# The written orders of five engines in a pipelined vision-tower kernel: one order exchanged for another

## The edit

Every engine's `step` is written in another order. The calls, their instructions and their waits stay; some calls are also written one step earlier or later, with the index s shifted to match. On GpSimd, counted from an image's rotation 0, `row_operators` moves from behind rotation 7 to behind rotation 2 of the next image, `image_rstd` from behind rotation 4 to behind rotation 5, and `add_bias` from behind rotation 0 to behind rotation 7 of the image before.

For ScalarE, TensorE and VectorE the diff is cut to the new lists: a "..." at the head of each stands for all of its lines that are taken out (the list of `step` in the kernel above has them).

```diff
@@ -383,18 +383,18 @@
         sp.dma_start(out[s - 2, 1 + t * P:1 + (t + 1) * P, :], h2[:, hp, t, :]).then_inc(out_done[hp], 16)
 def step(s):
+    rotate(s - 1, 3)
+    rotate(s - 1, 4)
+    load(s + 1)
+    rotate(s - 1, 5)
+    rotate(s - 1, 6)
+    rotate(s - 1, 7)
+    store(s - 3, 1)
+    rotate(s, 0)
+    rotate(s, 1)
     rotate(s, 2)
-    store(s - 3, 1)
-    rotate(s, 3)
-    rotate(s, 4)
-    load(s + 2)
     move(s)
-    rotate(s, 5)
-    rotate(s, 6)
     store(s - 2, 0)
-    rotate(s, 7)
-    rotate(s + 1, 0)
-    rotate(s + 1, 1)
 for s in range(-4, IMAGES + 6):
     step(s)
@@ -474,18 +474,18 @@
 pool.wait_ge(prep_done, 1)
 def step(s):
-    rotate(s, 4)
-    image_rstd(s + 1)
-    rotate(s, 5)
-    rotate(s, 6)
-    rotate(s, 7)
-    row_operators(s + 2)
     rotate(s + 1, 0)
-    add_bias(s + 1)
     rotate(s + 1, 1)
     rotate(s + 1, 2)
+    row_operators(s + 2)
     token_rstd(s)
     rotate(s + 1, 3)
+    rotate(s + 1, 4)
+    rotate(s + 1, 5)
+    image_rstd(s + 2)
+    rotate(s + 1, 6)
+    rotate(s + 1, 7)
+    add_bias(s + 2)
 for s in range(-4, IMAGES + 6):
     step(s)
@@ -618,66 +618,66 @@
     ins.then_inc(turned_copied, 1)
 act.wait_ge(prep_done, 1)
 def step(s):
...
+    weights_hi(s - 1, 15)
     exps(s, 1)
     exps(s, 2)
+    to_rotate(s + 1, 1)
     weights_hi(s, 0)
+    round_inner(s - 1, 1)
+    to_rotate(s + 1, 2)
+    inner_out(s - 1, 1)
     weights_hi(s, 1)
+    exps(s, 3)
     weights_hi(s, 2)
     attended_hi(s - 1, 3)
     exps(s, 4)
     weights_hi(s, 3)
     exps(s, 5)
+    to_rotate(s + 1, 3)
+    exps(s, 6)
     weights_hi(s, 4)
     exps(s, 7)
+    to_rotate(s + 1, 4)
     weights_hi(s, 5)
     coarse_out(s + 2)
     round_tokens(s)
     tokens_out(s)
     weights_hi(s, 6)
+    to_rotate(s + 1, 5)
+    attended_hi(s, 0)
     tanh(s, 0)
+    exps(s, 8)
     weights_hi(s, 7)
+    to_rotate(s + 1, 6)
     tanh(s, 1)
     exps(s, 9)
     weights_hi(s, 8)
+    to_rotate(s + 1, 7)
+    weights_hi(s, 9)
     exps(s, 10)
+    exps(s, 11)
+    values_hi(s + 1, 0)
+    exps(s, 12)
+    weights_hi(s, 10)
     tanh(s, 2)
+    attended_hi(s, 1)
+    values_hi(s + 1, 1)
     round_inner(s, 0)
     exps(s, 13)
     weights_hi(s, 11)
+    values_hi(s + 1, 2)
+    weights_hi(s, 12)
     inner_out(s, 0)
+    values_hi(s + 1, 3)
+    weights_hi(s, 13)
+    exps(s, 14)
+    tanh(s, 3)
+    input_hi(s + 2)
+    weights_hi(s, 14)
+    exps(s, 15)
+    attended_hi(s, 2)
+    exps(s + 1, 0)
+    to_rotate(s + 2, 0)
@@ -951,77 +951,77 @@
     ins.then_inc(q2t_ready, 1)
 def step(s):
+    scores(s - 1, 3)
+    down(s - 2, 1)
+    out_transposes(s - 2, 3)
+    values(s - 1, 0)
+    values(s - 1, 1)
+    attention_out(s - 1, 0)
+    transposes(s - 1, 3)
+    attention_out(s - 1, 1)
+    attention_out(s - 1, 2)
+    project(s, 3)
+    transposes(s - 1, 4)
+    transposes(s - 1, 5)
+    values(s - 1, 2)
+    values(s - 1, 3)
+    project(s, 4)
+    coarse(s + 1)
+    scores(s - 1, 4)
+    synthesise(s + 1)
+    transposes(s - 1, 6)
+    turn_tokens(s - 1)
+    values(s - 1, 4)
+    values(s - 1, 5)
+    out_transposes(s - 1, 0)
+    project(s, 5)
+    scores(s - 1, 5)
+    gate_up(s - 1, 0)
+    transposes(s - 1, 7)
+    project(s, 6)
+    transposes(s - 1, 8)
+    gate_up(s - 1, 1)
+    values(s - 1, 6)
+    project(s, 7)
+    transposes(s - 1, 9)
+    values(s - 1, 7)
+    scores(s - 1, 6)
+    project_v(s, 0)
+    transposes(s - 1, 10)
+    values(s - 1, 8)
+    gate_up(s - 1, 2)
+    out_transposes(s - 1, 1)
+    project_v(s, 1)
+    scores(s - 1, 7)
+    values(s - 1, 9)
+    transposes(s - 1, 11)
+    project_v(s, 2)
     turn_inner(s - 1, 0)
...
     transposes(s - 1, 12)
     values(s - 1, 10)
     transposes(s - 1, 13)
     values(s - 1, 11)
+    project_v(s, 3)
+    scores(s, 0)
     gate_up(s - 1, 3)
+    turn_input(s + 1)
     values(s - 1, 12)
     transposes(s - 1, 14)
+    out_transposes(s - 1, 2)
+    values(s - 1, 13)
     scores(s, 1)
+    project(s + 1, 0)
+    transposes(s - 1, 15)
     down(s - 1, 0)
     values(s - 1, 14)
+    project(s + 1, 1)
     transposes(s, 0)
+    scores(s, 2)
+    project(s + 1, 2)
     transposes(s, 1)
+    turn_inner(s - 1, 1)
+    transposes(s, 2)
     values(s - 1, 15)
@@ -1389,74 +1389,74 @@
         inner_scale(e, t)
 def step(s):
+    image_out(s - 1)
+    evict_scores(s - 3, 8)
+    evict_scores(s - 3, 9)
+    weights_lo(s - 3, 6)
+    image_stats(s - 1)
+    evict_scores(s - 3, 10)
+    attended_lo(s - 3, 0)
+    gate(s - 3, 0)
+    gate_up(s - 3, 0)
+    evict_scores(s - 3, 11)
+    weights_lo(s - 3, 7)
+    inner_peak(s - 3, 0)
+    reciprocals(s - 3, 1)
+    gate(s - 3, 1)
+    weights_lo(s - 3, 8)
+    gate_up(s - 3, 1)
+    normalise(s - 3, 1)
+    evict_scores(s - 3, 12)
+    weights_lo(s - 3, 9)
+    evict_scores(s - 3, 13)
+    reciprocals(s - 3, 2)
+    values_lo(s - 2, 0)
+    inner_peak(s - 3, 1)
+    gate(s - 3, 2)
+    weights_lo(s - 3, 10)
+    values_lo(s - 2, 1)
+    evict_scores(s - 3, 14)
+    gate_up(s - 3, 2)
+    attended_lo(s - 3, 1)
+    weights_lo(s - 3, 11)
+    values_lo(s - 2, 2)
+    evict_scores(s - 3, 15)
+    normalise_image(s - 1)
+    normalise(s - 3, 2)
+    values_lo(s - 2, 3)
+    weights_lo(s - 3, 12)
+    weights_lo(s - 3, 13)
+    evict_scores(s - 2, 0)
+    evict_scores(s - 2, 1)
+    input_lo(s - 1)
+    gate(s - 3, 3)
+    weights_lo(s - 3, 14)
+    gate_up(s - 3, 3)
+    attended_lo(s - 3, 2)
+    evict_scores(s - 2, 2)
     inner_peak(s - 3, 2)
...
     evict_scores(s - 2, 3)
     inner_peak(s - 3, 3)
+    weights_lo(s - 3, 15)
+    evict_scores(s - 2, 4)
     weights_lo(s - 2, 0)
+    reciprocals(s - 3, 3)
+    evict_scores(s - 2, 5)
     normalise(s - 3, 3)
     weights_lo(s - 2, 1)
     output(s - 3, 0)
+    output(s - 3, 1)
     weights_lo(s - 2, 2)
+    attended_lo(s - 3, 3)
+    evict_scores(s - 2, 6)
     reciprocals(s - 2, 0)
+    evict_scores(s - 2, 7)
     weights_lo(s - 2, 3)
+    residual(s - 2)
     weights_lo(s - 2, 4)
+    token_scales(s - 2)
     normalise(s - 2, 0)
     weights_lo(s - 2, 5)
```

More of the change, by code:

```diff
@@ L620, in step @@
             def step(s):
[L621 to L630, removed]
+                weights_hi(s - 1, 15)
                 exps(s, 1)
-                weights_hi(s - 1, 15)
                 exps(s, 2)
+                to_rotate(s + 1, 1)
                 weights_hi(s, 0)
-                to_rotate(s + 1, 0)
+                round_inner(s - 1, 1)
+                to_rotate(s + 1, 2)
+                inner_out(s - 1, 1)
                 weights_hi(s, 1)
-                round_inner(s - 1, 1)
-                to_rotate(s + 1, 1)
+                exps(s, 3)
                 weights_hi(s, 2)
-                inner_out(s - 1, 1)
                 attended_hi(s - 1, 3)
-                exps(s, 3)
                 exps(s, 4)
                 weights_hi(s, 3)
-                to_rotate(s + 1, 2)
                 exps(s, 5)
+                to_rotate(s + 1, 3)
+                exps(s, 6)
                 weights_hi(s, 4)
-                exps(s, 6)
                 exps(s, 7)
-                to_rotate(s + 1, 3)
+                to_rotate(s + 1, 4)
                 weights_hi(s, 5)
                 coarse_out(s + 2)
-                to_rotate(s + 1, 4)
                 round_tokens(s)
@@ L656, in step @@
                 weights_hi(s, 6)
+                to_rotate(s + 1, 5)
+                attended_hi(s, 0)
                 tanh(s, 0)
-                attended_hi(s, 0)
-                to_rotate(s + 1, 5)
+                exps(s, 8)
                 weights_hi(s, 7)
-                exps(s, 8)
+                to_rotate(s + 1, 6)
                 tanh(s, 1)
-                to_rotate(s + 1, 6)
                 exps(s, 9)
                 weights_hi(s, 8)
+                to_rotate(s + 1, 7)
+                weights_hi(s, 9)
                 exps(s, 10)
-                to_rotate(s + 1, 7)
+                exps(s, 11)
+                values_hi(s + 1, 0)
+                exps(s, 12)
+                weights_hi(s, 10)
                 tanh(s, 2)
-                weights_hi(s, 9)
+                attended_hi(s, 1)
+                values_hi(s + 1, 1)
                 round_inner(s, 0)
[L671 to L676, removed]
                 exps(s, 13)
                 weights_hi(s, 11)
+                values_hi(s + 1, 2)
+                weights_hi(s, 12)
                 inner_out(s, 0)
-                weights_hi(s, 12)
+                values_hi(s + 1, 3)
[8 more added lines that the diff above has]
+                to_rotate(s + 2, 0)
             for s in range(-4, IMAGES + 6):
@@ L954, in step @@
+                transposes(s - 1, 11)
+                project_v(s, 2)
                 turn_inner(s - 1, 0)
[L955 to L958, removed]
                 transposes(s - 1, 12)
                 values(s - 1, 10)
-                scores(s - 1, 7)
-                project_v(s, 2)
                 transposes(s - 1, 13)
                 values(s - 1, 11)
+                project_v(s, 3)
```

(47 more changed lines are left out.)

## What the kernel has to compute

```python
h = wavelet_tokens(x)                    # Haar analysis, gated bands, synthesis
h = concatenate([cls_tok, h])            # 257 tokens
h = h + attention(layernorm(h))          # 16 heads of 64, rope on q and k, linear bias, causal
h = h + ffn(layernorm(h))                # ternary weights, 8-bit rounded activations, silu(gate) * up, down

# attention
q = q * cos + rotate_half(q) * sin       # k alike
scores = q @ k.T / sqrt(192) + alibi; scores[causal == 0] = -1e9
out = softmax(scores) @ v                # then w_out
```

## The kernel as it stood

| | |
|---|---|
| median of 3 runs | 1881.06 us (1880.7 to 1882.88) |
| the profiled execution | 1886.03 us, span 1883.9 us |
| busy, share of the span | PE 90%, DVE 80%, ACT 72%, POOL 61% |
| chain that ended last | PE 55%, DVE 20%, POOL 9%, issue 5% |
| POOL busy in all | 1154.8 us, of it 8.22 us in the first 150 us |
| the rotations' three operations on POOL, busy | 344.3 us (cos, L455), 326.8 us (sin, L459), 332.2 us (add, L463) |
| granted TensorE clock of the execution | 0.957 of full speed |

### Its profile

How to read it: one execution, slowest core, us unless ns; L and a number is a source line. 1 busy time by engine, 2 the same in 40 slices (tenths; PEclk the granted TensorE clock), 3 DMA queues, 4 the chain that set the end, 5 groups by cost and what they waited for, 6 DMA issues and landing times.

```text
span 1883.9 us, 49300 instructions
## 1 busy us (share of the span) xinstructions
PE 1694.6 (90%) x16742; PEld 1283.8 (68%) x16742; DVE 1503.2 (80%) x4964; ACT 1350.1 (72%) x3808; POOL 1154.8 (61%) x1291
## 2 busy tenths in 40 slices
PE   2846899999999999999999999999999999999975
PEld 1733577777777777777776777777777777767752
DVE  2271788888898888888888988888888888898874
ACT  0112677788887878777878878788877878877862
POOL 0007666666667777666666677777666666666600
PEclk7866899999999999999999999999999999999996
DMA  8402222212222222222212222222222222222200
GB/s 231 163 6 57 57 52 51 56 47 60 56 59 55 63 63 63 62 55 56 53 51 58 57 58 57 63 63 63 64 57 55 55 50 56 56 56 52 61 7 12
DMA packets 98075, 113.76 MB, mean 60 GB/s; under 512 B 22721, under 2 KB 60066, under 8 KB 97570
## 3 DMA queue, kind: packets, MB, share of 16 engines
q1 hardware_dynamic: 97826, 110.61, 22.5%
HBM read 26.62 MB, written 8.42 MB: 19 GB/s over the span
## 4 chain that ended last, share of the span: by engine, by line
PE 55%; DVE 20%; POOL 9%; issue 5%; SPq 4%; ACT 4%; DMA 3%; DVEq 0%; POOLq 0%; ACTq 0%
PE bank L691 26%; PE bank L797 6%; PE bank L930 5%; PE bank L786 4%; PE bank L784 3%; DVE arena L1216 3%; POOL arena L463 3%; POOL rot L459 3%; DMA rot<-rq 3%; DVE xn L1361 3%; PE bank L941 2%; PE bank L808 2%; SPq L353 2%; POOL arena L455 2%; PE bank L725 2%
## 5 line engine op out<-in xcount | busy, mean ns | idle before, releaser
L455 POOL TENSOR_TENSOR arena<-rq,cos 128x256 f32<-128x256 f32 (+1 forms) x384 | 344.3, 911 | 291.9 <-ACT rq L497 291.9
L506 ACT ACTIVATE arena<-arena,nm 128x129 f32<-128x129 f32 (+1 forms) x1024 | 455.3, 454 | 27.9 <-DVE nm L1216 27.8
L459 POOL TENSOR_TENSOR rot<-rot,sin 128x512 f32<-128x512 f32 x256 | 326.8, 1277 | 158.0 <-DMA rot<-rq 157.6
L691 PE MATMUL bank<-xt_h,weights 128*128 128x256 f16 x2048 | 384.1, 276 | 12.0 <-ACT rq L497 7.5
L1224 DVE TENSOR_TENSOR ptr_l<-bank,ptr_h 128x384 f16<-128x384 f32 x512 | 280.6, 548 | 130.9 <-ACT ptr_h L516 129.7
L463 POOL TENSOR_TENSOR arena<-arena,rot 128x256 f32<-128x256 f32 (+1 forms) x384 | 332.2, 880 | 37.3 <-POOL rot L459 0.9
L516 ACT ACTIVATE ptr_h<-bank 128x384 f16<-128x384 f32 x512 | 251.0, 490 | 122.6 <-PE bank L797 116.4
L1216 DVE CUSTOM_DVE_ANT_0 arena<-bank,bias 128x129 f32<-128x129 f32 (+1 forms) x1024 | 313.4, 350 | 3.4 <-issue 0.2
L497 ACT ACTIVATE rq<-bank,bqk 128x256 f32<-128x256 f32 x512 | 214.6, 471 | 98.7 <-PE bank L691 84.4
L691 PE MATMUL bank<-xt_l,weights 128*128 128x256 f16 x1024 | 282.1, 275 | 0.0
L797 PE MATMUL bank<-eye,arena 128*128 128x128 f32 x1536 | 247.5, 277 | 10.9 <-DVE ptr_l L1224 7.6
(11 more groups left out here) (187 smaller groups left out, 3217.9 us busy)
## 6 DMA issues: line engine op xcount, KB each, us to landing
rot<-rq SPq DMA_DIRECT2D x1024, 64.0 KB, 2.0
arena<-in_x SPq DMA_DIRECT2D x4, 2048.0 KB, 15.1
xin<-in_x SPq DMA_DIRECT2D x32, 256.0 KB, 2.9
hr<-hr SPq DMA_DIRECT2D x32, 256.0 KB, 2.9
out<-h SPq DMA_DIRECT2D x64, 128.0 KB, 1.9
arena<-in_L_attn_w_qkv SPq DMA_DIRECT2D x2, 1536.0 KB, 6.4
arena<-in_L_attn_w_out SPq DMA_DIRECT2D x1, 1024.0 KB, 9.9
arena<-in_L_ffn_w_gate SPq DMA_DIRECT2D x1, 1024.0 KB, 7.0
```

The costliest lines, as they stand in the source:

```text
L455: ins = pool.tensor_tensor(dst, rq[:, g % 2, :, cols], cos[:, cols].unsqueeze(1).broadcast_to([P, 2, cols.stop - cols.start]), ALU.mult)
L459: pool.tensor_tensor(r, r, sin[:, :].unsqueeze(1).broadcast_to([P, 2, SIDE]), ALU.mult).then_inc(t2_ready, 1)
L506: act.activation(cols, cols, ACT.Exp, bias=nm[:, t, h:h + 1], scale=-1.0, accum_out=rs[:, t, h:h + 1]).then_inc(e_done, 1)
L691: ins = pe.matmul(dst, lhs[l], rhs[r], start=start and n == 0, stop=stop and n == len(parts) - 1)
```

## Expected

The prediction took TensorE to bound the steps, with at most 57 us to win. It took a net gain of 0.4 us per step, 13 us in 32 steps, giving 1868 us, with a range of 1842 to 1899 us.

## Timing with the edit

Change in run time: -3.3%.

| | before | after |
|---|---|---|
| median | 1881.05 us (1880.7 to 1882.88, 4 runs) | 1818.38 us (1816.82 to 1821.92, 4 runs) |
| ratio | | 0.9668, 95% interval 0.9651 to 0.9684 |
| span of the profiled execution | 1883.9 us | 1816.7 us |
| PE, DVE, ACT busy in all | 1694.6, 1503.2, 1350.1 us | 1678.3, 1488.2, 1325.0 us |
| granted TensorE clock | 0.957 | 0.958 |

The change makes the kernel 3.3% faster, 63 us. The residual runs once per step, so a step takes (1851.5 - 263.9)/31 = 51.2 us before and (1784.3 - 261.8)/31 = 49.1 us after. From the last residual to the end it is 32.4 us in both. So 65 us of the 67 us between the two spans lie in the steps, 2.1 us in each.

A forecast was written before the change was run, and what follows sets the result against it.

The forecast's parts named there:

- what it hung the gain on: TensorE's wait for ScalarE before a token transpose, 4.5 us over 9.8 steps, expected to shrink, plus a little of the rest.
- The wait for the low half: A projection on TensorE waits for VectorE's low half of the values, 9.5 us over 9.8 steps; expected to stay.
- 0.4 us net per step: Net gain expected on TensorE, from the token wait and a little of the rest: 13 us in 32 steps.
- The bound of 57 us: The most an order could win: TensorE's idle time of about 1.8 us per step, times 32 steps.
- The prediction's strongest rival: `row_operators` ahead of `coarse` delays rotations and synthesis; a projection waits 0.8 us more per step, 1907 us; slower: chance 0.34.
- `row_operators` for 1.9 us: On GpSimd, 4.5 us per step outside the rotations, less `add_bias` 1.23 and two rstd of 0.66.
- not 0.7: On GpSimd, `token_rstd` was to come 0.7 us later, with `row_operators` ahead of it in place of `add_bias`.
- The wait at `turn_tokens`: TensorE's token transpose waits for ScalarE, 4.5 us over 9.8 steps; two more `values` calls ahead should shrink it.

## Review

### Why the prediction was wrong

The prediction had the direction and the limiting engine right, and the size wrong: it gave 1868 us in a range of 1842 to 1899, and the kernel took 1818.38 us. It gave "faster" a chance of only 0.53, and what it hung the gain on is a quarter of what was measured, so that the direction came out is in part luck.

**The main cause of the result.** TensorE bounds the steps, and the new lists let it run without waiting for VectorE and ScalarE: its idle time falls from 14.0 to 0.8 us in the 400 us from 800 to 1200, and a step from 51.2 to 49.1 us. The largest part is 1.2 us per step at value projection 2, which used to wait for VectorE's low half of value projection 1. With `normalise_image` (VectorE normalises the next image's input) alone put back ahead of that low half in the new kernel, the time rose by 41 us to 1859.68 us, and the wait came back as 27.7 us in 23 steps (25.6 us in the kernel before). That shows that this place is needed for 41 of the 63 us, not that it is enough: the same call moved alone in the old lists gained nothing.

**Step that failed: "The wait for the low half keeps nearly the same distance, and I leave it."** The prediction measured the distance on TensorE's list alone, and there it is nearly the same: from value projection 1 to 2 TensorE has 3.2 us of work before and 2.9 us after. But the wait was made on VectorE's list: `attended_lo`, an eviction of scores and `normalise_image` (1.83 us in the step looked at) stood ahead of the low half; the new list has `attended_lo` and `normalise_image` behind it. This left out a term of 1.2 us per step, 38 us in 32 steps. The two distances, TensorE's between two calls and that of the engine which works for it between the same two, have to be read side by side.

**The term that was mis-sized: 0.4 us net per step.** Measured were 2.1 us: 1.18 us at value projection 2, 0.50 us at `turn_tokens` (this alone is near the forecast 0.4), 0.33 and 0.22 us at two more places that the prediction did not look for (projection 5 to `transposes` 7, gate and up 1 to projection 6).

**The bound of 57 us was too low as well.** It took one step of 50.9 us, where the mean is 51.2, and counted only idle time of matmuls. The time that TensorE was held up is longer than that: one stall in the trace of the kernel before has 1.02 us of idle matmul but 1.43 us without a weight load, since the last matmuls before it still count as busy. In all, TensorE's busy time fell by 16.3 us although its instructions stayed the same. The Trainium skill states a rule for this in "Perfetto Trace Analysis", section "Identifying the Most-Contended Engine": busy matmul time is no good measure of how close a kernel is to its roofline, because matmuls are pipelined, and headroom is judged by the share of the peak rate that the matmuls reach and by the busy share of weight loads. This trace agrees for the weight loads: from 800 to 1200 us busy matmul time rose by 3.4% (385.96 to 399.17), busy weight loads by 4.5% (294.39 to 307.51), and the steps per microsecond by 51.2/49.1 = 4.3%.

**GpSimd: the cost named was harmless.** The prediction's strongest rival was that `row_operators`, now inside the run of rotations, would make a projection wait 0.8 us more per step (1907 us). It cost nothing: from 400 to 1600 us the kernel after has one kind of wait left on TensorE, 1.5 us in all for ScalarE's copy of the turned inner values, and the new lists with GpSimd's old one took 1819.09 us against 1818.38. The prediction also took `row_operators` for 1.9 us, by subtracting the busy times of lines from the engine's total. Its five operations take 0.21, 0.61, 1.27, 0.40 and 0.29 us, 2.8 us together. In the new lists GpSimd's new order therefore lets `token_rstd` end 3.2 us behind the residual instead of 2.2 us with GpSimd's old order (22 steps each), 1.1 us later and not 0.7. It made no difference, on an engine that waits 7 to 9 us in every step in one place.

**The wait at `turn_tokens`: right in kind.** The prediction expected it to shrink because TensorE has more calls between `attention_out` and `turn_tokens`; they are two `values` and also one `transposes`. The traces fit: `token_rstd` ends 3.1 us behind the residual before and 3.2 us after, so the tokens come no earlier from it, while `turn_tokens` starts 5.8 and 6.4 us behind the residual. No run gave TensorE this distance alone in the new lists.

**What single moves show.** In the old lists, moving `normalise_image` behind the low halves removed the 1.2 us wait and gave nothing (1886.08 us), because scores 1 and `turn_input` then waited for VectorE instead. Moving `turn_tokens` behind two more calls on TensorE, 0.7 us of work, lost 0.6% (1894.22 us), and both moves in one kernel 1.4% (1907.55 us). Cutting two thirds of the low-half subtraction of six heads out of VectorE's work in this stretch gained nothing clear of noise by itself (1879.43 us against 1880.82); the same for six heads elsewhere in the step gained 6 us (1875.15 us); with `normalise_image` moved as well the first of them gained 10 us (1871.81 us against 1882.33). So the place where a stall shows was held by more than one limit, and the new lists moved several at once: `normalise_image` and `attended_lo` behind the low half, and scores 1, `values` 12 and `transposes` 14 behind `turn_input`.

**What stays open.** Which further moves are needed beside that of `normalise_image`, so that its gain lasts to the end of the step, has not been isolated. The new order in half of a step took 1976.26 us, with new waits at the seams. A single engine's new list was not tried on TensorE, VectorE or ScalarE, since they share banks in a fixed order of use. That the gain of the step lies in the lists of these three and SyncE is shown; how it is shared among them is not.

### What to carry to other kernels

Where engines with fixed lists feed one another, read a stall from both lists: the time between two calls on the engine that waits, and the whole work between the same two calls on the engine that it waits for, with what happens to stand in between. A wait that disappears is no gain until the next few calls have been followed to the end of the step. Count headroom by the weight loads and by the mean over many steps, not by the idle matmul time of one; and ask first whether an engine has slack: GpSimd waits 7 to 9 us in every step here, and its new order was worth nothing that could be measured (1819.09 against 1818.38 us).

### What the runs showed of the hardware

The same `normalise_image` operation (128x256, float32, source and target in SBUF) took from 400 to 1553 ns. Its median over the run was 878 ns before and 411 ns after:

```profile
L1361 DVE TENSOR_SCALAR xn<-hh,mv,rstd x64: 408/878/1553, 140.2 to 1728.8; 128x256 f32<-128x256 f32 x64
```

```profile
L1361 DVE TENSOR_SCALAR xn<-hh,mv,rstd x64: 400/411/1337, 140.5 to 1670.8; 128x256 f32<-128x256 f32 x64
```

Before, it stood beside GpSimd's rotations. The two operations of one image, and what GpSimd did meanwhile:

```profile
1009.76 1.05 DVE L1361 TENSOR_SCALAR xn<-hh,mv,rstd 128x256 f32<-128x256 f32 x1
1010.73 0.86 DVE L1361 TENSOR_SCALAR xn<-hh,mv,rstd 128x256 f32<-128x256 f32 x1
```

```profile
1009.38 1.28 POOL L459 TENSOR_TENSOR rot<-rot,sin 128x512 f32<-128x512 f32 x1
1010.80 0.64 POOL L463 TENSOR_TENSOR arena<-arena,rot 128x256 f32<-128x256 f32 x1
```

After, they start while GpSimd's last operation of the image (`add_bias`) runs, or behind it:

```profile
1028.75 0.71 DVE L1361 TENSOR_SCALAR xn<-hh,mv,rstd 128x256 f32<-128x256 f32 x1
1029.38 0.40 DVE L1361 TENSOR_SCALAR xn<-hh,mv,rstd 128x256 f32<-128x256 f32 x1
```

```profile
1028.04 1.27 POOL L473 TENSOR_TENSOR hr<-hh,ob 128x512 f32<-128x512 f32 x1
```

The lengthening is not a slower rate but a wait for the end of GpSimd's operation. In both traces every one of these operations that took over 0.45 us ends 0.15 us behind the end of a GpSimd operation (as here, 1010.81 behind 1010.66 and 1029.46 behind 1029.31). The 31 of the kernel after beside which GpSimd did nothing took 400 to 404 ns. With GpSimd's old list on the new ones the median was 750 ns. The Trainium skill states a cause in "SBUF — State Buffer", section "Summary: rules for kernel authors": where VectorE is in a two-port mode, or has two inputs in SBUF while GpSimd's operation reads SBUF, the second one to issue is fully blocked until the first finishes, and the advice is to schedule whichever is off the critical path. The ends of the operations agree with this; which mode VectorE was in is not in the traces.

In the new lists this did not decide the time: with GpSimd's old list the operation was nearly twice as long, and the kernel took 1819.09 us against 1818.38. In the kernel before it stood ahead of the low half that TensorE waits for, so that 1.83 us there instead of 0.8 us made the 1.2 us wait longer; by how much, no run isolates.
